# The first of three attentions cut into nine query tiles, two of them half size, in a four-layer convolution sequence on eight cores

**Trace summary.** One profiled execution on the slowest core, in us unless ns is written; L12 is line 12 of the kernel. 1 busy time (PEld: TensorE's weight loads), 2 busy tenths in 40 slices (PEclk: granted clock), 3 DMA queues, 4 the chain that ended last, 5 costly groups with the idle time before them and its releaser, 6 DMA issues. The chain is left out here.

```text
span 1805.1 us, 42909 instructions; the slowest of 8 cores (1777.4 to 1805.1 us)
## 1 busy us (share of the span) xinstructions
PE 1593.9 (88%) x17493; PEld 1398.1 (77%) x17493; DVE 1226.6 (68%) x1831; ACT 932.7 (52%) x2161; POOL 726.1 (40%) x324
## 2 busy tenths in 40 slices
PE   6996799999999999858999999999986899965674
PEld 5883588888888888737999999999975699943453
DVE  2337788888888888456687778767444777426564
ACT  3665255555555555445655655665655555623342
POOL 1002898898888888333310110111001600015552
PEclk9998799999999999968999999999988699976888
DMA  3236311111111110036300000000047202247773
GB/s 77 66 68 209 79 35 34 48 48 33 43 45 43 39 48 24 24 106 217 101 1 26 26 14 13 26 26 1 13 124 184 69 1 70 59 131 239 259 255 116
DMA packets 104592, 137.05 MB, mean 76 GB/s; under 512 B 19475, under 2 KB 85093, under 8 KB 104389
## 3 DMA queue, kind: packets, MB, share of 16 engines
q1 hardware_dynamic: 91413, 86.90, 17.3%
q0 software_dynamic: 12976, 47.32, 8.0%
HBM read 86.99 MB, written 47.19 MB: 74 GB/s over the span
## 5 line engine op out<-in xcount | busy, mean ns | idle before, releaser
L831 POOL TENSOR_TENSOR W_pool<-V,v 128x2048 f32<-128x2048 f32 x96 | 492.2, 5218 | 86.7 <-PE psum L564 58.1
L807 DVE TENSOR_TENSOR W<-V,psum 128x2048 f32<-128x2048 f32 x160 | 401.6, 2563 | 6.5 <-ACT v L687 6.5
L1085 PE MATMUL psum<-attention_V_hi,attention_e_hi 128*128 128x258 f32 x1024 | 294.0, 287 | 5.0 <-DVE attention_y L1222 4.0
L1089 PE MATMUL psum<-attention_V_hi,attention_e_lo 128*128 128x258 f32 x1024 | 289.9, 283 | 0.0
L1087 PE MATMUL psum<-attention_V_lo,attention_e_hi 128*128 128x256 f32 x1024 | 288.3, 282 | 0.0
L1265 DVE TENSOR_TENSOR attention_e_lo<-attention_e,attention_e_hi 128x512 fp32r<-128x512 f32 x256 | 185.5, 728 | 111.3 <-ACT attention_e_hi L1155 110.8
L1154 ACT ACTIVATE attention_e<-psum 128x512 f32<-128x512 f32 x256 | 153.0, 598 | 185.7 <-PE psum L1038 185.4
L1085 PEld LDWEIGHTS psum<-attention_V_hi,attention_e_hi 128*128 128x128 f32 x1024 | 194.4, 190 | 17.2 <-issue 6.0
L1087 PEld LDWEIGHTS psum<-attention_V_lo,attention_e_hi 128*128 128x128 f32 x1024 | 195.0, 190 | 9.8
L1089 PEld LDWEIGHTS psum<-attention_V_hi,attention_e_lo 128*128 128x128 f32 x1024 | 194.3, 190 | 0.0
L564 PE MATMUL psum<-W,att 128*32 128x256 f32 x2560 | 180.1, 402 | 4.9 <-DVE W L807 4.8
(11 more groups left out here) (244 smaller groups left out, 3264.3 us busy)
## 6 DMA issues: line engine op xcount, KB each, us to landing
corners_dram<-attention_zeros SPq DMA_DIRECT2D x20, 512.0 KB
e_dram<-S SPq DMA_DIRECT2D x16, 512.0 KB, 5.8
att<-e_dram SPq DMA_DIRECT2D x64, 128.0 KB, 2.8
x_in<-in_x_dram SPq DMA_DIRECT2D x32, 128.0 KB, 2.1
x_in<-in_x_dram SPq DMA_DIRECT2D x64, 64.0 KB, 2.7
x_row<-in_x_dram SPq DMA_DIRECT2D x32, 128.0 KB, 2.1
x_dram<-xn SPq DMA_DIRECT2D x32, 128.0 KB, 2.0
h_dram<-h_out SPq DMA_DIRECT2D x32, 128.0 KB
```

The lines of the kernel that those rows point to most:

```text
L807: nc.vector.tensor_tensor(W[:, w % WS], V2[:, c * LC:(c + 1) * LC, :], psum[:, V1[s % 2], None, a * C:(a + 1) * C].broadcast_to([P, LC, C] ...
L831: nc.gpsimd.tensor_tensor(W_pool[:, w % WP], V2[:, c * LC:(c + 1) * LC, :], v1[:, s % 2, a, None, :].broadcast_to([P, LC, C]), ALU.mult).t ...
L1085: nc.tensor.matmul(psum[:, j, 0:C + 2], e_hi[:, k % RING, part], V_hi[:, k, :], start=first, stop=False)
L1089: m = nc.tensor.matmul(psum[:, j, 0:C + 2], e_lo[:, k % RING, part], V_hi[:, k, :], start=False, stop=final)
```

**Starting point.**

- time, median of 3: 1807.51 us
- time, lowest and highest: 1806.35, 1894.72 us
- profiled execution: its own time: 1806.99 us
- profiled execution: span of its slowest core: 1805.1 us
- spans of the eight cores: 1777.4 to 1805.1 us
- busy share of the span: TensorE, VectorE, ScalarE, GpSimd: 88%, 68%, 52%, 40%
- remainder of 128x512 (L1265, VectorE), mean of one: 728 ns
- row maximum of 128x512 (L1175, VectorE), mean of one: 686 ns
- writes of zeros during the first attention: 20 of 512 KB

**Computes.**

```python
def _L1_conv_ref(x, kernel_f, kernel_g, kernel_h, gamma):
    B, H, W, C = x.shape                  # one image: 64 x 64 pixels, 256 channels
    N = H * W
    xf = x.reshape(B, N, C)
    f = jnp.einsum('bnc,cd->bnd', xf, kernel_f)
    g = jnp.einsum('bnc,cd->bnd', xf, kernel_g)
    h = jnp.einsum('bnc,cd->bnd', xf, kernel_h)
    s = jnp.einsum('bnd,bmd->bnm', g, f)
    beta = jax.nn.softmax(s, axis=-1)
    o = jnp.einsum('bnm,bmc->bnc', beta, h)
    return gamma * o.reshape(B, H, W, C) + x
...
x = _L0_conv_ref(x, ...)
x = _L1_conv_ref(x, ...)     # "attention1" in the kernel
x = _L2_conv_ref(x, ...)     # "window" in the kernel, by the same function attention()
x = _L3_conv_ref(x, ...)
```

**Change tried.** The query tiles of the first attention get sizes of their own: 2 parts of 128, then seven times 4, then 2. The counts of semaphores, the places of loads and stores and the list of units follow the sizes, so the first tile has 16 units of maxima ahead of it and one transposition of maxima instead of two. In the first attention ScalarE rounds 8 parts of V (not 12) before its first exponential; the parts that are left, in both attentions, follow at steps 3, 5, 7 and so on instead of 0, 1, 2, 3. Sizes of the window attention are as before.

```diff
-    subs = [SUB] * LAST + [last_sub or SUB]
+    subs = sizes or [SUB] * COUNT
+    before = [sum(subs[:t]) for t in range(COUNT + 1)]
+    evens = [sum((n + 1) // 2 for n in subs[:t]) for t in range(COUNT + 1)]
+    odds = [sum(n // 2 for n in subs[:t]) for t in range(COUNT + 1)]
...
+    def sub_of(n):
+        return n // MC if n < MAXU else n - MAXU if n < NU - 2 else 2 * (n - NU + 2)
+
+    units_of = [[n for n in range(NU) if sub_of(n) < subs[t]] for t in range(COUNT)]
+    units_before = [sum(len(u) for u in units_of[:t]) for t in range(COUNT + 1)]
...
-    FIRST_PARTS = 12
+    FIRST_PARTS, PART_AT = 12 if channel else 8, 3
...
-                    at = slice(tiles[t] * QT, tiles[t] * QT + sub * P)
+                    at = slice(first + before[t] * P, first + before[t + 1] * P)
...
-                    wait(sp, y_done, t * SUB)
+                    wait(sp, y_done, before[t])
...
-                for n in range(NU):
+                for n in units_of[0]:
...
-                            if k == 0 and t > 0:
+                            if k == 0 and t > 0 and j < subs[t - 1]:
...
-                            if final and j == 1:
+                            if final and j == 1 and subs[t] > 2:
                                 m.then_inc(summed, 1)
...
-                        if t == 0 and k < NPART - FIRST_PARTS:
-                            v_part(FIRST_PARTS + k)
+                        part, rest = divmod(k - PART_AT, 2)
+                        if t == 0 and rest == 0 and 0 <= part < NPART - FIRST_PARTS:
+                            v_part(FIRST_PARTS + part)
...
-                        if j == 0:
-                            dve.wait_ge(summed, t + 1)
+                        if j == 0 and subs[t] > 2:
+                            dve.wait_ge(summed, sum(n > 2 for n in subs[:t + 1]))
                         else:
                             dve.wait_ge(probs_free, (t + 1) * MT)
...
-                for n in range((K_PARTS - 1) * KP // BANK, NU):
+                for n in units_of[0][(K_PARTS - 1) * KP // BANK:]:
...
+    sizes1 = [2] + [SUB] * 7 + [2]
+
     def store_x2(sp, t, y_slot, sem):
-        sp.dma_start(x2[t * QT:(t + 1) * QT, :].rearrange("(j p) c -> p j c", p=P), y_slot).then_inc(sem, 16)
+        at = slice(sum(sizes1[:t]) * P, sum(sizes1[:t + 1]) * P)
+        sp.dma_start(x2[at, :].rearrange("(j p) c -> p j c", p=P), y_slot[:, 0:sizes1[t]]).then_inc(sem, 16)
...
-                attention(nc, chip, "attention1", range(NT), fg_rows[0:D], fg_rows[D:2 * D], pixels(h), pixels(x1), 1.0, gamma,
-                          None, None, store_x2, clear_rest, constants, affine=(g_out, be_out))
+                attention(nc, chip, "attention1", range(len(sizes1)), fg_rows[0:D], fg_rows[D:2 * D], pixels(h), pixels(x1), 1.0, gamma,
+                          None, None, store_x2, clear_rest, constants, sizes=sizes1, affine=(g_out, be_out))
```

More of the change, by code:

```diff
@@ L864, in attention @@
 def attention(nc, chip, name, tiles, k_dram, q_dram, v_dram, x_dram, scale, gamma, channel, values, store,
-              background=None, preload=None, y=None, y_free=None, last_sub=None, affine=None):
+              background=None, preload=None, y=None, y_free=None, sizes=None, first=0, affine=None):
     chip.part = name
@@ L884, in attention @@
     NU = len(units)
-    last_units = [n for n in range(NU) if units[n] == "turn" or (n // MC if n < MAXU else n - MAXU) < subs[LAST]]
-    def units_of(t):
-        return last_units if t == LAST else range(NU)
+    def sub_of(n):
+        return n // MC if n < MAXU else n - MAXU if n < NU - 2 else 2 * (n - NU + 2)
+    units_of = [[n for n in range(NU) if sub_of(n) < subs[t]] for t in range(COUNT)]
+    units_before = [sum(len(u) for u in units_of[:t]) for t in range(COUNT + 1)]
     def unit_place(n, t):
-        return t * NU + units_of(t).index(n)
+        return units_before[t] + units_of[t].index(n)
     Q_AT = 5
@@ L907, in attention @@
     NPART = MT // VP
-    FIRST_PARTS = 12
+    FIRST_PARTS, PART_AT = 12 if channel else 8, 3
     VL = 4
-    SET_UP = 4
+    SET_UP = 5
     with ExitStack() as ctx:
@@ L964, in unit_bank @@
         def unit_bank(n, t):
-            return FIRST_BANKS[n % len(FIRST_BANKS)] if t == 0 else 6 + units_of(t).index(n) % 2
+            return FIRST_BANKS[units_of[0].index(n) % len(FIRST_BANKS)] if t == 0 else 6 + units_of[t].index(n) % 2
         with nc.Block() as block:
@@ L1002, in _ @@
                         store(sp, tiles[t - 1], y[:, (t - 1) % 2], stored[(t - 1) % 2])
-                sp.wait_ge(y_done, LAST * SUB + subs[LAST])
+                sp.wait_ge(y_done, before[COUNT])
                 store(sp, tiles[LAST], y[:, LAST % 2], stored[LAST % 2])
@@ L1015, in unit @@
                     u, bank = t % 2, unit_bank(n, t)
-                    wait(pe, unit_free, n + 1 - len(FIRST_BANKS) if t == 0 else unit_place(n, t) - 1)
+                    wait(pe, unit_free, unit_place(n, t) + 1 - (len(FIRST_BANKS) if t == 0 else 2))
                     if units[n] == "max":
@@ L1070, in _ @@
                             for w in unit_at[k]:
-                                if w in units_of(t + 1):
+                                if w in units_of[t + 1]:
                                     unit(w, t + 1)
@@ L1077, in _ @@
                             part = slice(j * P, (j + 1) * P)
-                            if k == 0 and t > 0:
+                            if k == 0 and t > 0 and j < subs[t - 1]:
                                 if j % 2 == 0:
-                                    pe.wait_ge(y_done, (t - 1) * SUB + j // 2 + 1)
+                                    pe.wait_ge(y_done, before[t - 1] + j // 2 + 1)
                                 else:
-                                    pe.wait_ge(odd_read, (t - 1) * 2 + j // 2 + 1)
+                                    pe.wait_ge(odd_read, odds[t - 1] + j // 2 + 1)
                             first, final = k == 0, k == MT - 1
@@ L1112, in odd_products @@
                     for j in range(1, subs[t], 2):
-                        act.wait_ge(factored, 2 * t + j // 2 + 1)
+                        act.wait_ge(factored, evens[t] + j // 2 + 1)
                         nc.scalar.activation(y[:, t % 2, j, :], psum[:, j, 0:C], ACT.Copy,
@@ L1176, in unit @@
                         if n == subs[t] * MC - 1:
-                            dve.wait_ge(unit_free, t * NU + n + 1)
+                            dve.wait_ge(unit_free, unit_place(n, t) + 1)
                             nc.vector.tensor_reduce(top[:], tops[:], AX.X, ALU.max).then_inc(chained, 1)
@@ L1189, in unit @@
                                               psum[0:2, bank, 0:2 * P]).then_inc(unit_free, 1)
-                        if h == 1:
+                        if n == units_of[t][-1]:
                             dve.wait_ge(unit_free, unit_place(n, t) + 1)
@@ L1203, in finish @@
                     if affine:
-                        dve.wait_ge(x_steps, 2 * SUB * (t + 1))
+                        dve.wait_ge(x_steps, 2 * before[t + 1])
                     wait(dve, stored[u], 16 * stores_before[t])
                     if channel:
-                        dve.wait_ge(unit_free, t * NU + len(units_of(t)))
+                        dve.wait_ge(unit_free, units_before[t + 1])
                     for j in range(0, subs[t], 2):
                         pair = slice(j, min(j + 2, subs[t]))
-                        if j == 0:
-                            dve.wait_ge(summed, t + 1)
+                        if j == 0 and subs[t] > 2:
+                            dve.wait_ge(summed, sum(n > 2 for n in subs[:t + 1]))
                         else:
                             dve.wait_ge(probs_free, (t + 1) * MT)
-                        wait(dve, y_done, t * SUB)
-                        wait(dve, odd_read, (t - 1) * 2 + j // 2 + 1)
+                        wait(dve, y_done, before[t])
+                        if t > 0:
+                            wait(dve, odd_read, odds[t - 1] + min(j // 2 + 1, subs[t - 1] // 2))
                         nc.vector.reciprocal(inv[:, pair, None], psum[:, pair, C:C + 1]).then_inc(inverted, 1)
-                        dve.wait_ge(inverted, 2 * t + j // 2 + 1)
+                        dve.wait_ge(inverted, evens[t] + j // 2 + 1)
                         if gamma is not None:
@@ L1224, in finish @@
                     for j in range(1, subs[t], 2):
-                        dve.wait_ge(odd_read, 2 * t + j // 2 + 1)
+                        dve.wait_ge(odd_read, odds[t] + j // 2 + 1)
                         nc.vector.tensor_tensor(y[:, u, j, :], y[:, u, j, :], x_in[:, u, j, :], ALU.add).then_inc(y_done, 1)
@@ L1232, in _ @@
                 nc.vector.memset(top[:], 0.0).then_inc(set_up, 1)
+                nc.vector.memset(tops[:], 0.0).then_inc(set_up, 1)
                 for c in range(K_PARTS):
@@ L1296, in channel_parts @@
                     pool.wait_ge(loaded[u], 16 * LOADS * (t // 2 + 1))
```

(16 more changed lines are left out.)

**Estimate beforehand.** TensorE was taken to bound the first attention's steps, VectorE's maxima its start. Gains and give-backs came to about +0.5 us; the third tile's load wait, about 13 us with the clock fall, made it 1821 us, range 1802 to 1832.

**Outcome.** Run time went up by 1.1%.

The changed kernel takes 1834.85 us (median of 4, 1827.27 to 2003.62) against 1807.17 us of the kernel before; the ratio is 1.0113, 95% interval [1.0059, 1.0167], so the change costs about 20 us. (In the highest execution of the changed kernel one die ran at a lower clock; without the highest of each kernel the medians are 1829.92 and 1806.83 us, and the ratios leave such executions out.) The forecast was 1821 us, 1802 to 1832.

A forecast was written before the change was run, and what follows sets the result against it.

The forecast's parts named there:

- The wait: Second tile, step 5: the third tile's load queues behind the zeros, so TensorE stands about 11 us, with a clock fall 13.
- the end of the transfers: Zeros begin near 842 us; 10.5 MB at 351 GB/s with the DMA engines full last until about 873 us.
- The clock term: TensorE after standing in the second tile: a clock fall like the start's raises the loss from about 11 to 13 us.
- a draw, +0.5 us: First attention before counting the third tile's load: gains and give-backs sum to about +0.5 us, nothing.
- the start: Before the first exponential: 16 maxima fewer and eight parts of V rounded bring it from 822.0 to near 809 us, 13 gained.
- The wait for the ninth part of V: First tile, step 3: its load lands at 815.6 us where the step would come near 811.5, costing 4 us.
- The first tile's pace: Steps of 256 queries: VectorE's remainder and two maxima outlast TensorE's 1.3 us; 16 steps x 0.3 = 5 us lost.
- The maxima that moved under the steps: 16 maxima move from the start under TensorE-bound steps, 0.22 us each, giving back 3.5 us.
- the ninth boundary with the short steps: One more tile boundary, and shorter steps in which latencies hide less well, cost about 2 us.
- a gain of 1 in the gaps and at the tail: Later gaps in V and the tail of the first attention give about 1 us back.

**Why the prediction was right.**

**The direction and the main cause were right.** The forecast was a small loss, 1821 us, because the load of the third tile would stand behind 10.5 MB of zeros. That is what happened: ScalarE waited 15.7 us for this load on core 1 and TensorE 13.7 us for ScalarE. With the zeros put behind the load and nothing else altered, the first attention shrank from 561.1 to 545.3 us, so the wait is 15.8 us of the 21.7 us that the change cost in this stage (539.4 before). And the old kernel, with eight full tiles, lost 13.1 us when only its zeros were held back to about 869 us. The cause is the distance from the start of the zeros to the end of the first tile. On core 1, before, the zeros had left SyncE 26 us before that end; after, 13 us behind it, since the first tile started 15 us earlier and became 15 us shorter while the spread conversions of V, which the zeros wait for, moved their start from 836.0 to 843.0 us.

**The wait was put at 11 us for TensorE and 13 with the clock; it was 13.7 and about 16.** The zeros were expected from 842 us and the tile's end at 857; both were close (843.0 and 854.8). What was sized too small is the end of the transfers: the load was thought to land with the zeros, near 873 us, but the DMA engines were full until 876 us (busy share 1.06 from 874 to 876, 0.37 in the next two), and ScalarE had the load at 878.4. With the load on GpSimd's queue ScalarE's wait fell to 6.7 us: the load was issued 8.6 us sooner behind the end of the first tile, so that much was SyncE's issues of zeros, 21 of them in 24.4 us. The rest goes with the full DMA engines: 10.1 us from issue to use, against 5.5 with the zeros behind the load. The Trainium skill, "DMA: Bandwidth & Descriptors", section "Issuing engines are not separate DMA queues", says that transfers from any engine run on the same 16 DMA engines and interleave, and that issuing from several saves only the issuer's time, which is usually small beside the transfer. The trace agrees with the first half: on GpSimd's queue the load's packets ran from 865.1 to 869.5 us, among the zeros, which went on until 877.8. The issuer's time was 8.6 us here and not small beside 10.1.

**The clock term held.** After 13.7 us without a product TensorE ran at a granted clock of 0.52 (879 to 886 us), near 1.2 GHz; a step took 3.46 us there instead of 1.66. On core 1 the second tile took 78.1 us, and 61.8 without the wait: 2.6 us more than the 13.7, where 2 were put for the clock.

**Without the wait the change was called a draw, +0.5 us; it is a loss of 5.9 us.** The step that failed is the start: the first exponential was to come 13 us earlier, of which the first tile was to give back 9, so that 4 us were left. Nothing was left. With the zeros behind the load the start and the first tile together took 74.3 us instead of 99.9 (mean of the cores), 25.7 us less, and the half tile that was taken out costs TensorE 32 steps of 0.83, 26.6 us, at the other end: a loss of 0.9. The terms:

- The start was to gain 13; it gained 10.3 in the changed kernel (37.6 to 27.3 until the first exponential) and 9.8 with the zeros behind the load. GpSimd took the difference. While it made four remainders of V one behind the other, 4.6 us, one instruction of VectorE stood still: on six cores the negation of the row maxima, 128x4, 2.8 to 4.7 us instead of 0.17, on two the first remainder, 3.2 us instead of 0.42, and each ended within 0.3 us of the last of the four. In the kernel before VectorE only reduced maxima out of PSUM during these four, on all eight cores, and none took longer than 0.69 us. Without the hold the first exponential of the six cores would come about 24.4 us behind the stage's start (an estimate: their mean, 27.9, less what the negation took too long), and that is the 13 of the sum. No run tested it by moving GpSimd's work.
- The wait for the ninth part of V was put at 4. ScalarE waited 2.1 and 2.4 us for it on two cores and not at all on six. With V as before the first tile took 42.2 us instead of 46.1, so the number came out, but by luck: 3 of the 4 us lie at steps 10 to 23, where on core 1 a step beside a remainder of V on GpSimd took 2.25 to 2.79 us instead of 1.53.
- The first tile's pace was set by VectorE as forecast: 1.53 us a step where TensorE alone needs 0.83 + 2 x 0.22 = 1.27, so about 4 in 16 steps against the 5 of the sum.
- The maxima that moved under the steps, 3.5, the ninth boundary with the short steps, 2, and a gain of 1 in the gaps and at the tail were not measured one by one. Together they held: from the first exponential of the last full tile to the stage's end it took 63.5 us before and 94.9 with the zeros behind the load, and without the 26.6 us of the half tile that is 4.8 more, against 4.5. The six full tiles between grew by 0.2, so 0.9 + 0.2 + 4.8 = 5.9.

The Trainium skill, "SBUF — State Buffer", section "Who interferes with whom", says that a VectorE instruction with two inputs in SBUF contends with a GpSimd instruction that reads SBUF, and that the port pair they share is an exclusive lock. The trace agrees for the first remainder, which has two such inputs: 3.18 us on core 1, over the rest of GpSimd's four instructions.

**What to carry to other kernels.**

When a change makes a stage's first piece shorter or starts it earlier, look up what runs in the background under that piece and what is queued behind it: a bulk transfer that was hidden with 26 us to spare became the end of the critical path. Put the small load that the next piece needs ahead of the bulk transfer in program order; this cost nothing that the stage shows and removed 15.8 us. And a stage start that VectorE bounds is not shortened for free by a smaller first tile: the same maxima come back under short steps, where VectorE is again the slower one, and what VectorE reads from SBUF moves under GpSimd's work.

**What was not expected of the hardware.**

Twenty-one issues of 512 KB writes (the last of 256 KB) held SyncE for 24.4 us, 1.16 us each, while a single load's issue next to an empty queue took 0.32 and 0.43 us. It is not the size of a write that makes its issue slow: the first two of the 21 took 0.36 and 0.42 us, the sixth to the eighteenth 1.22 to 1.26 each. That the writes still under way hold them back is likely and not shown. With GpSimd issuing, the load was out 8.6 us sooner behind the end of the first tile and used 9.0 us sooner. And one VectorE instruction of 0.17 or 0.42 us was stretched to 2.8 to 4.7 us beside four GpSimd instructions on SBUF, on each of the eight cores.
